# Relation sums with fixed addresses, and dense attention with swapped operands for four heads

**Trace summary.** The page is one execution under the profiler, slowest core; times in us unless marked ns, Lnnn a source line. Parts: engine busy times, 40 slices in busy tenths (PEclk is TensorE's granted clock), DMA queues, the critical chain, the costliest instruction groups (busy, mean ns, idle before and its releaser), DMA issues. The chain is left out here.

```text
span 8000.1 us, 91059 instructions
## 1 busy us (share of the span) xinstructions
PE 5600.3 (70%) x24489; PEld 4229.3 (53%) x24490; DVE 4317.6 (54%) x6605; ACT 2341.7 (29%) x4130; POOL 1463.3 (18%) x1601
## 2 busy tenths in 40 slices
PE   0223788787886889895878287288538888875976
PEld 0001344444443566684756176277428888874854
DVE  6101599747996222324862702100158888876857
ACT  0000211121111333221642022133126666643621
POOL 0774266504663000010000000200200000000000
PEclk9656899998997899997989698699866656557978
DMA  0111433443334000142410021344324344422300
GB/s 25 35 33 70 169 108 98 96 205 123 109 109 76 14 16 8 46 122 67 133 48 2 3 63 37 128 152 152 109 66 144 130 137 135 134 65 85 114 12 16
DMA packets 379876, 678.59 MB, mean 85 GB/s; under 512 B 94754, under 2 KB 306907, under 8 KB 372156
## 3 DMA queue, kind: packets, MB, share of 16 engines
q1 hardware_dynamic: 304364, 519.11, 19.7%
q0 software_dynamic: 75344, 157.40, 7.5%
HBM read 503.61 MB, written 172.62 MB: 85 GB/s over the span
## 5 line engine op out<-in xcount | busy, mean ns | idle before, releaser
L1442 PE MATMUL ps<-acc,att_ring 125*125 125x65 f32 (+1 forms) x7500 | 1464.3, 376 | 244.9 <-DVE att_ring L1296 220.9
L1442 PEld LDWEIGHTS ps<-acc,att_ring 125*125 125x125 f32 x7500 | 1373.0, 255 | 332.6 <-DVE att_ring L1296 231.9
L599 POOL DMA_INDIRECT sum_rows_in<-rel_table,rel_row x880 | 838.7, 953 | 467.4 <-issue 229.4
L678 PE MATMUL ps<-sum_hot_cell,sum_hot_src 128*128 128x500 bf16 x2640 | 756.8, 391 | 214.9 <-issue 162.4
L623 DVE TENSOR_SCALAR sum_hot_cell<-x_nodes 128x1500 bf16<-128x1500 f16 (+1 forms) x880 | 894.7, 1017 | 2.2 <-issue 2.2
L545 PE MATMUL ps<-rel_diag,rel_xt 128*128 128x512 f32 x800 | 436.3, 694 | 409.3 <-ACT rel_stage L504 188.2
L1371 ACT ACTIVATE att_ring<-att_rows,att_src 125x625 f32<-125x625 f32 x750 | 576.4, 814 | 290.3 <-PE ps L1442 289.3
L1280 DVE TENSOR_TENSOR att_ring<-att_ring,att_rows 125x3125 f32<-125x3125 f32 x150 | 511.8, 3412 | 229.9 <-ACT att_ring L1371 229.1
L780 PE MATMUL ps<-aux,sum_wide 125*125 125x256 f32 x2500 | 578.3, 387 | 54.0 <-ACT sum_wide L729 54.0
L942 POOL COPY aux<-prep_xin 128x256 f32 x75 | 30.0, 412 | 3166.0 <-DVE prep_xin L977 3166.0
L683 PE MATMUL ps<-sum_rows_in,sum_hot 128*128 128x256 f32 x1760 | 581.6, 412 | 36.3 <-issue 35.7
(11 more groups left out here) (423 smaller groups left out, 7147.8 us busy)
## 6 DMA issues: line engine op xcount, KB each, us to landing
att_cell<-cells SPq DMA_DIRECT2D x150, 781.2 KB, 4.6
att_masks<-masks SPq DMA_DIRECT2D x150, 762.9 KB
rel_table<-rel_stage SPq DMA_DIRECT2D x50, 2048.0 KB, 6.3
ffn_w<-in_L_ffn_W SPq DMA_DIRECT2D x64, 1024.0 KB, 7.2
sum_cell<-cells SPq DMA_DIRECT2D x250, 156.2 KB, 2.2
masks<-sum_stage POOLq DMA_DIRECT2D x25, 762.9 KB, 11.9
sum_rows_in<-rel_table,rel_row POOLq DMA_INDIRECT x880
cells<-x_nodes SPq DMA_DIRECT2D x5, 2031.2 KB
```

What stands on the lines that cost most here:

```text
L599: pool.indirect_dma_start(rows_in[:, b, u, :], None, table, bass.IndirectOffsetOnAxis(rows[:, k:k + 1], 0)).then_inc(gathered[b], 16)
L678: pe.matmul(K.ps[:, bass.ds(side * 4 + j, 1), 0:BW].rearrange("p a n -> p (a n)"), hot_src[:, b, u, :], hot_cell[:, b, u, j * BW:(j + 1) * ...
L1442: pe.matmul(K.ps[0:NPT, u, 0:f + 1], ring[0:NPT, b % RB, v, u * NPT:(u + 1) * NPT], node_rows[s][0:NPT, h, :], start=s == 0, stop=s == NT ...
```

**Old kernel.**

| stretch (us of the profile) | stage | length us | PE busy us | DVE busy us | granted clock of PE |
|---|---|---|---|---|---|
| whole span | all (the profiled execution took 8001.8 us) | 8000.1 | 5600.3 | 4317.6 | 0.809 |
| 950 to 1550 | first relation sum, without its ends | 600 | 487.91 | 546.02 | 0.95 |
| 1850 to 2530 | second relation sum | 680 | 578.50 | 621.37 | 0.93 |
| 3880 to 4080 | att1, middle (899 matmul records) | 200 | 190.02 | 181.53 | 1.00 |
| 5090 to 5700 | sorted experts | 610 | 465.17 | 25.48 | 0.92 |
| 6000 to 7100 | att2, without its ends | 1100 | 934.56 | 961.68 | 0.61 |
| 7350 to 7560 | att3, middle | 210 | 200.30 | 197.85 | 1.00 |

**Computes.**

```python
def _rel_graph_conv_bdd(x, src, dst, etype, norm, w, loop_w, bias):
    xs = x[src].reshape(e, nb, -1)
    msg = jnp.einsum('ebi,ebio->ebo', xs, w[etype]).reshape(e, -1) * norm
    return jax.ops.segment_sum(msg, dst, num_segments=n) + bias + x @ loop_w

def _gat(x, src, dst, W, a_src, a_dst, b, heads, ch, concat):
    h = (x @ W).reshape(n, heads, ch)
    es, ed = (h * a_src).sum(-1), (h * a_dst).sum(-1)
    e = jax.nn.leaky_relu(es[src] + ed[dst], SLOPE)
    m = jax.ops.segment_max(e, dst, num_segments=n)
    w = jnp.exp(e - m[dst])
    alpha = w / jax.ops.segment_sum(w, dst, num_segments=n)[dst]
    return jax.ops.segment_sum(h[src] * alpha[:, :, None], dst, num_segments=n).reshape(n, heads * ch) + b

# third feed-forward layer: each token goes to 2 of 8 experts
h = jax.nn.gelu(xf @ W1[e] + b1[e], approximate=False)
out = out + w_dense[:, e:e + 1] * (h @ W2[e] + b2[e])
```

**Modification.**

1. `edge_sum_cells`: the loops of DVE and PE are written out, with fixed addresses of the slots, and PE reads the two tile numbers of a group ahead of its waits. PE's address in PSUM still comes from a register.
2. `dense_attention`: the ring has four blocks. The masks and cells of the start are loaded by `AttentionInput.first`, called from the `node_pass` ahead. The first block goes through its steps in five parts. With four heads the node rows (65 columns) are the stationary operand and the attention weights the moving one, 500 and 125 columns; the turned result is copied out, transposed back by PE and copied again. ScalarE runs one Exp of a column at the start.
3. `sorted_experts`: PE transposes the rows of the next block between the two products of this one, DVE instead of ScalarE copies them from PSUM, and they have a semaphore of their own.

```diff
-            with dve.Fori(0, NG // RING) as it:
-                for b in range(RING):
-                    g = it * RING + b
-                    hold(dve, s_mm, (g + 1) * G)
-                    for u in range(G):
-                        k = bass.ds(g * G + u, 1)
-                        dve.tensor_scalar(hot[:, b, u, :], K.row_f[:, :], K.slot_dst[:, k], weights[:, k],
-                                          ALU.is_equal, ALU.mult).then_inc(s_hot, 1)
-                        dve.tensor_scalar(hot_src[:, b, u, 0:P - 2], K.row_b[:, 0:P - 2], K.src_part[:, k], None,
-                                          ALU.is_equal).then_inc(s_hot, 1)
-                        dve.tensor_scalar(hot_cell[:, b, u, :], K.columns[:, :, 0:CW], K.cell[:, k], None,
...
+            for g in range(NG):
+                b = g % RING
+                if g >= RING:
+                    dve.wait_ge(s_mm, (g - RING + 1) * G + 1)
+                for u in range(G):
+                    k = slice(g * G + u, g * G + u + 1)
+                    dve.tensor_scalar(hot[:, b, u, :], K.row_f[:, :], K.slot_dst[:, k], weights[:, k],
+                                      ALU.is_equal, ALU.mult).then_inc(s_hot, 1)
+                    dve.tensor_scalar(hot_src[:, b, u, 0:P - 2], K.row_b[:, 0:P - 2], K.src_part[:, k], None,
+                                      ALU.is_equal).then_inc(s_hot, 1)
+                    dve.tensor_scalar(hot_cell[:, b, u, :], K.columns[:, :, 0:CW], K.cell[:, k], None,
+                                      ALU.is_equal).then_inc(s_hot, 1)
...
         @block.tensor
         def _(pe):
-            pe.sem_inc(s_mm, SLOTS)
+            pe.sem_inc(s_mm, 1)
...
-            with pe.Fori(0, NG // RING) as it:
-                for b in range(RING):
-                    g = it * RING + b
-                    hold(pe, gathered[b], (it + 1) * (16 * G))
-                    hold(pe, s_hot, (g + 1) * (G * 3))
-                    for q in range(G // PAIR):
-                        tile = nc.values_load(K.tile_of[0:1, bass.ds(g * G + q * PAIR, 1)], engines=[pe.engine], min_val=0,
-                                              max_val=NT - 1)
-                        side = tile % 2
-                        hold(pe, s_free, tile + 1)
...
+            for g in range(NG):
+                b = g % RING
+                tiles = [nc.values_load(K.tile_of[0:1, k:k + 1], engines=[pe.engine], min_val=0, max_val=NT - 1)
+                         for k in range(g * G, (g + 1) * G, PAIR)]
+                pe.wait_ge(gathered[b], (g // RING + 1) * (16 * G))
+                pe.wait_ge(s_hot, (g + 1) * (G * 3))
+                for q, tile in enumerate(tiles):
+                    side = tile % 2
+                    hold(pe, s_free, tile + 1)
+                    for u in range(q * PAIR, q * PAIR + PAIR):
+                        for j in range(whole):
+                            pe.matmul(K.ps[:, bass.ds(side * 4 + j, 1), 0:BW].rearrange("p a n -> p (a n)"), hot_src[:, b, u, :],
+                                      hot_cell[:, b, u, j * BW:(j + 1) * BW], start=False, stop=True, skip_group_check=True)
+                        if rest:
+                            pe.matmul(K.ps[:, bass.ds(side * 4 + 3, 1), D:D + rest * NPT].rearrange("p a n -> p (a n)"), hot_src[:, b, u, :],
+                                      hot_cell[:, b, u, whole * BW:many * NPT], start=False, stop=True, skip_group_check=True)
+                        pe.matmul(K.ps[:, bass.ds(side * 4 + 3, 1), 0:D].rearrange("p a n -> p (a n)"), hot[:, b, u, :], rows_in[:, b, u, :],
+                                  start=False, stop=True, skip_group_check=True).then_inc(s_mm, 1)
 
...
+                early(sp)
             if table is not None:
...
+class AttentionInput:
+
+
+    CELLS, MASKS = 3, 3
...
+    def mask_in(self, sp, n):
+
+        b = n % self.MASKS
+        sp.dma_start(self.masks[0:NPT, b, 0:N], self.K.masks[n % NT, 0:NPT, :]).then_inc(self.s_mask[b], 16)
+
+    def cell_in(self, sp, i):
+
+        b, g, q = i % self.CELLS, i // UN % (NT // UN), i % UN
+        sp.dma_start(self.cell[:, b, 0:UN * GW].rearrange("p (s n) -> p s n", n=GW),
+                     self.K.cells[g, q * UN:(q + 1) * UN].rearrange("s p n -> p s n")).then_inc(self.s_cell[b], 16)
+
+    def first(self, sp):
+
+        for n in range(self.MASKS):
+            self.mask_in(sp, n)
+        for i in range(self.CELLS):
+            self.cell_in(sp, i)
+
+
+def dense_attention(K, tag, given, heads, loops, bias_name, relu=False, to_aux=False):
...
-    RB, CB3, MB = 3, 3, 3
+    RB, CB3, MB = 4, given.CELLS, given.MASKS
     BAND = 4 * NPT
+    W = f + 1
+    across = W <= P
+    MM, OUTS = (2, 2) if across else (UN, 2 * UN)
...
+                parts = UN if b == 0 else 1
                 if b % UN == 0:
                     dve.wait_ge(s_rows, (r + 1) * 2)
-                here = ring[0:NPT, b % RB, :, :]
-                dve.tensor_tensor(here, here, rows[0:NPT, r % 2, 1, :].unsqueeze(1).to_broadcast([NPT, UN, GW]),
-                                  ALU.add).then_inc(s_w, 1)
+                for i in range(parts):
+                    n = UN // parts
+                    dve.wait_ge(s_z, b * UN + (i + 1) * n)
+                    here = ring[0:NPT, b % RB, i * n:(i + 1) * n, :]
+                    dve.tensor_tensor(here, here, rows[0:NPT, r % 2, 1, :].unsqueeze(1).to_broadcast([NPT, n, GW]),
+                                      ALU.add).then_inc(s_w, n)
...
             def evict(r):
 
                 h, g = r // NG5, r % NG5
+                act.wait_ge(s_mm, (r + 1) * NT * MM - (MM - 1))
+                if across:
+                    side = r % 2 * 2
+                    if r > 0:
+                        act.wait_ge(s_back, r)
+                    act.copy(turned[0:W, 0:BAND], K.ps[0:W, side, 0:BAND]).then_inc(s_turned, 1)
+                    act.wait_ge(s_mm, (r + 1) * NT * MM)
+                    act.copy(turned[0:W, BAND:GW], K.ps[0:W, side + 1, 0:NPT]).then_inc(s_turned, 1)
+                    return
                 for u in range(UN):
                     act.wait_ge(s_mm, ((r + 1) * NT - 1) * UN + u + 1)
                     act.copy(sums[0:NPT, g * UN + u, h * f:(h + 1) * f], K.ps[0:NPT, u, 0:f]).then_inc(s_out, 1)
-                    act.copy(total[0:NPT, g * UN + u, h:h + 1], K.ps[0:NPT, u, f:f + 1]).then_inc(s_out, 1)
-
+                    act.copy(total[0:NPT, g * UN + u, h:h + 1], K.ps[0:NPT, u, f:W]).then_inc(s_out, 1)
+
+            def settle(r):
+
+                h, g = r // NG5, r % NG5
+                act.wait_ge(s_back, r + 1)
+                back = K.ps[0:NPT, 4, 0:UN * W].rearrange("p (u w) -> p u w", w=W)
+                act.copy(sums[0:NPT, g * UN:(g + 1) * UN, h * f:(h + 1) * f], back[:, :, 0:f]).then_inc(s_out, 1)
+                act.copy(total[0:NPT, g * UN:(g + 1) * UN, h:h + 1], back[:, :, f:W]).then_inc(s_out, 1)
+
+            act.activation(warm[:, :], K.ones[:, 0:1], ACT.Exp)
...
-                if q == 0 and r > 0:
+                if q == RB - 3 and r > 0:
                     evict(r - 1)
+                if across and q == RB - 2 and r > 0:
+                    settle(r - 1)
             evict(NGR - 1)
+            if across:
...
+            def turn_back(r):
+
+                pe.wait_ge(s_turned, (r + 1) * 2)
+                if r > 0:
+                    pe.wait_ge(s_out, r * OUTS)
+                for u in range(UN):
+                    mm = pe.transpose(K.ps[0:NPT, 4, u * W:(u + 1) * W], turned[0:W, u * NPT:(u + 1) * NPT], K.ident[0:W, 0:W])
+                mm.then_inc(s_back, 1)
...
-                pe.wait_ge(s_p, b + 1)
                 for v in range(UN):
                     s = q * UN + v
+                    pe.wait_ge(s_p, b * UN + (v + 1 if b == 0 else UN))
+                    if across:
+                        side = r % 2 * 2
+                        if s == 0 and r > 1:
+                            pe.wait_ge(s_turned, (r - 1) * 2)
+                        pe.matmul(K.ps[0:W, side, 0:BAND], node_rows[s][0:NPT, h, :], ring[0:NPT, b % RB, v, 0:BAND],
+                                  start=s == 0, stop=s == NT - 1).then_inc(s_mm, 1)
+                        pe.matmul(K.ps[0:W, side + 1, 0:NPT], node_rows[s][0:NPT, h, :], ring[0:NPT, b % RB, v, BAND:GW],
+                                  start=s == 0, stop=s == NT - 1).then_inc(s_mm, 1)
+                        continue
                     for u in range(UN):
                         if s == 0 and r > 0:
...
+                if across and q == 0 and r > 0:
+                    turn_back(r - 1)
...
                     n = it * 2 + b
                     e = nc.values_load(K.block_expert[0:1, bass.ds(n, 1)], engines=[sp.engine], min_val=0, max_val=7,
                                        skip_runtime_bounds_check_because="it counts 7 comparisons")
+                    hold(sp, s_tr, n + 1)
```

(110 more changed lines are left out.)

87 lines of the change are left out of this document (29 added, 58 removed).

**Forecast.** With the changes, DVE was to set the pace in the relation sums and four-head attention. Gains of 110 (sums) + 160 (four-head attention) + 75 (stage starts) + 60 (experts) = 405 us gave 7610 us, range 7500 to 7740.

**Outcome.** The edit saved 3.7% of the run time.

The changed kernel takes 7721.43 us, the median of 4 runs (7714.48 to 7726.52), against 8015.12 us (8012.77 to 8017.80, 4 runs): a ratio of 0.963, 95% interval 0.9618 to 0.9643. Its profiled execution has a span of 7712.8 us, 287.3 us less than before; PE's granted clock over the span rose from 0.809 to 0.850.

The account below looks back on a forecast made before the run.

Parts of the forecast that it names:

- Four-head attention: Attention with four heads: swapped roles and a fourth ring slot make DVE the limit, about 10.3 us a block; 160 us saved.
- The danger that the forecast named: Four-head attention: PE stays at the lower clock, about 12.5 us a block, 80 us more; with slower sums 8160; slower 0.04.
- Relation sums: Both relation sums: register reads moved ahead of waits let DVE set the pace, 1.34 us a slot; 110 us saved in all.
- Stage starts: Starts of three stages: loading masks a stage ahead and splitting the first block returns 75 of 85.9 us of DVE waits.
- Sorted experts: Sorted experts: transposing a block ahead, with DVE copying, removes PE's 60.5 us wait and the table loads; 60 us saved.

**Why the prediction came out as it did.**

The forecast was 7610 us with a range of 7500 to 7740, and the kernel took 7721.43 us, near the slow end: a gain of 294 us where the four terms made 405. That it fell inside the range is in part luck: the relation sums gave about a tenth of their 110 us, and the experts gave 36 us more than forecast, without which the kernel would have taken about 7757 us, outside the range. The main cause of the gain is the four-head attention with its operands swapped: of two kernels that copy the results out at the same place in the one-head stages, and differ in this stage alone, the one with the old operands took 131 us more in its stretch (1508.6 us against 1377.6).

**Four-head attention, forecast 160 us and a share of the stage starts: right.** The stretch became 169.0 us shorter. The forecast said that PE would stream 625 columns a source tile at about 5.2 us a block at the upper clock, and that DVE's three passes would then set the pace at about 10.3 us. The trace after has PE start a source tile every 1.05 us (5.3 us a block), blocks of 10.1 us, and DVE busy for 694.95 of 700 us. Before, PE ran at a granted clock of 0.61 and a block took 11.7 us; after, at 0.86. With the old operands and the new ring of four blocks, the clock was 0.62 and a block 11.7 us again, so the ring is not what freed DVE. The danger that the forecast named, PE staying at the lower clock with more columns to stream, did not come.

**Relation sums, forecast 110 us: this is the step that failed.** It read DVE's idle time of 47.8 us in 500 as the price of PE's register reads, "nearly all behind PE", while PE showed "issue" about once a group. The profile put 32.1 of the 47.8 us down to PE, and even these were no waits for PE: the product that DVE's semaphore asked for had ended before DVE stopped in 47.3 of the 47.8 us, about 4 us earlier. The sums became 10.4 us shorter (by two other traces 19 and 20), and the pace was 338 slots in 500 us before and after. What stops DVE are the gathers of edge rows, which the idle column doesn't name. With the gathers left out the changed kernel took 7589.52 us, 132 us less, with 379 slots in 500 us and DVE never idle; with the loops of before and the gathers left out, the pace was the same 379 slots. So the written-out addresses had nothing to give in DVE's pace. That DVE's own work would set the pace once the stops were gone was right (the forecast's 1.34 us a slot, against 1.32; these rates make 62 us a sum, where it took 55). With PE's register reads and computed addresses replaced by a fixed list the kernel took 7698.99 us, 22 us less, and the two sums were 13 to 27 us shorter than in three traces of the changed sums, which bounds what the register work was worth. The gathers cost this even where PE uses other rows and doesn't wait for them (7713.46 us); through what they stop DVE and PE stays open.

**Stage starts, forecast 75 us: the waits went, and most of the gain was given back.** The wait for masks fell from 85.9 us to 12.6, and PE's first product of the first one-head stage came 28.4 us earlier, 18 of them won after the sums. But the change also tied the copy of a finished group to the ring's length, so that with four blocks ScalarE makes it one block later, and PE, which is full in the one-head stages, waits for it before it may overwrite the sums: 27.4 us in all. The two stretches that hold the one-head stages gained 7.2 and 2.6 us. With this copy put back into the first block the kernel took 7672.97 us, and the two stretches became 14.5 and 20.4 us shorter. The forecast did not look at where the copy moves; with it in its old place the term was sized well: 7.2 + 14.5 = 22 and 2.6 + 20.4 = 23 us in the one-head stages, and 30 us in the four-head stage for loads, split block and ring together.

**Sorted experts, forecast 60 us: the right mechanism, over a third too small.** From the first to the last output of the experts it took 565.7 us before and 469.7 after, 96 us less. PE's wait for the transposed rows, 60.5 us, went, and a wait of 8.1 for a load of biases came in its place, 52 us less; the term left out that the transposing ahead also hides the other gaps of PE: its wait for the activated rows fell from 31.9 us to 18.2, and its first product's busy time from 247.1 us to 229.3. These three make 84 of the 96; the rest isn't told apart. The table loads of ScalarE, which the forecast let go as well, went by half: 32 before, 16 after, of 1.28 us each.

Together: the sums gave 100 us less than forecast, the one-head stages 40 less (9.8 for two thirds of the 75), the four-head stretch 16 less (169 for 160 and a third of the 75), the experts 36 more. That is 120 us, near the 118 us between the forecast gain of 405 and the 287 of the two profiled executions (294 by the medians).

**What to carry to other kernels.**

Where a profile says that an engine waits for another, count whether what it waits for had not long been done. Where two engines idle beside a third that shows gaps inside work without a wait, look for what runs beside all of them before the gap is put down to the third engine's own instructions; leaving that work out once is a cheap test. Where TensorE runs at the lower clock and loads a new stationary operand for few columns, try swapping the operands so that the many columns move, which was worth 131 us here: the price is one transposition back a group. A buffer that is made longer moves every step that was counted from its length: look at each, above all at what frees an accumulator.

**What the runs showed of the hardware.**

Gathers of 128 rows of 1 KB issued by GpSimd beside DVE's one-hots go with stops of GpSimd (about 2 us), DVE (about 1.2 us) and PE (products 0.7 to 1.4 us apart), whether or not the rows are waited for; a slot takes 1.48 us with them and 1.32 without. In the first sum of the changed kernel DVE stopped 50 times, nearly always at every eighth gather; with PE's register reads left out it stopped 31 times, mostly at every twelfth. The Trainium skill, SBUF — State Buffer, section "SBUF: two separate sides", warns that a DMA issued from GpSimd's queue needs descriptors which GpSimd writes, and that it is locked out of the shared ports while DVE runs an operation in a 2-port mode. The trace agrees in so far as GpSimd stands still beside DVE's one-hots, for 2.06 us at 1311.26; but DVE stands still with it, for 1.15 us. That the stops come from these ports, and why PE is held as well, no run here shows.

Computed addresses cost DVE nothing in the pace of a loop of three operations of 1.32 us together (379 slots in 500 us both ways, without gathers).

The float32 matmul with 500 and 125 moving columns beside 65 stationary ones ran at a granted clock of 0.86 in a stretch in which PE waited for DVE 200 us of 700; that with 65 moving columns beside 125 stationary ones ran at 0.62 in a stretch in which PE was busy for 602 us of 700.
